# Edge gathers of a graph layer that wait for the landing of the group in front

### Which function is being tuned?

```python
edge_index = jnp.stack([src, dst])
xn = _layernorm(x, axis=-1)
x = x + _L0_gnn_ref(xn, edge_index, ...) + _L0_mix_ref(xn[None], ...)[0]
x = x + _L0_ffn_ref(_layernorm(x, axis=-1)[None], ...)[0]
# _L0_gnn_ref
msg_sum = jax.ops.segment_sum(x[src], dst, num_segments=n)
cnt = jax.ops.segment_sum(jnp.ones_like(dst, dtype=x.dtype), dst, num_segments=n)
mean = msg_sum / jnp.maximum(cnt, 1.0)[:, None]
sage = mean @ W_l.T + b_l + x @ W_r.T
out = jax.nn.relu(jax.nn.relu(sage) @ W_ln.T + x)
# _L0_mix_ref: linear attention of 8 heads (k^T v over all nodes), then an MLP
# _L0_ffn_ref: a shared MLP of width 1024 plus the top 2 of 8 experts of width 1024
```

### Which lines change?

Before its first gather, a group b > 0 now waits until all 7 gathers of group b - 1 of the same iteration have landed. Group 0 has no such wait at its start; instead its second gather waits until its own first one has landed. Two registers, `landed` and `begun`, hold the counts and grow by 16 x 7 with each iteration. `S["const"]` is long reached then.

```diff
--- before.py
+++ after.py
@@ -504,12 +504,20 @@
             group = pool.alloc_register("group")
             pool.reg_mov(group, 2)
             pool.reg_mov(turn16, 16)
+            landed, begun = pool.alloc_register("landed"), pool.alloc_register("begun")
+            pool.reg_mov(landed, 16 * U)
+            pool.reg_mov(begun, 16)
 
             def gather_edges(b):
                 pool.wait_ge(S["const"], 3)
                 pool.wait_ge(S[f"idx{b}"], turn16)
                 pool.wait_ge(S["pass_"], group)
+                if b:
+                    pool.wait_ge(s_row[b - 1], landed)
                 for u in range(U):
+                    if b == 0 and u == 1:
+                        pool.wait_ge(S["const"], 3)
+                        pool.wait_ge(s_row[b], begun)
                     pool.indirect_dma_start(
                         out=ring[b][:, u, 0:D], out_offset=None, in_=xn_d,
                         in_offset=IND(ap=idx_s[b][:, u:u + 1], axis=0)).then_inc(s_row[b], 16)
@@ -519,6 +527,8 @@
                 for b in range(RING):
                     gather_edges(b)
                 pool.reg_add(turn16, turn16, 16)
+                pool.reg_add(landed, landed, 16 * U)
+                pool.reg_add(begun, begun, 16 * U)
 
             with pool.Fori(0, KI) as it:
                 plain((it,))
```

### Where does the old version spend its time?

How to read it: one execution, slowest core, us unless ns; L and a number is a source line. 1 busy time by engine, 2 the same in 40 slices (tenths; PEclk the granted TensorE clock), 3 DMA queues, 4 the chain that set the end, 5 groups by cost and what they waited for, 6 DMA issues and landing times. The chain is left out here.

```text
span 2732.2 us, 51839 instructions
## 1 busy us (share of the span) xinstructions
PE 2347.7 (86%) x12344; PEld 2021.9 (74%) x12345; DVE 1080.5 (40%) x3518; ACT 801.2 (29%) x1897; POOL 1849.2 (68%) x1790
## 2 busy tenths in 40 slices
PE   0688867877789999999999999999999999983998
PEld 0455556666678888888888888888888888873987
DVE  8545533333333334333344334344433334323211
ACT  1233312222223323232332323233232332331332
POOL 2677767777777777777777777777777777720221
PEclk9999978888899999999999999999999999997999
DMA  8333433333345555565555655555565555523764
GB/s 276 85 104 100 121 94 113 107 113 110 113 147 173 167 151 177 144 180 161 156 176 146 180 158 159 172 146 177 142 181 170 144 175 144 176 75 110 230 186 105
DMA packets 256255, 405.92 MB, mean 149 GB/s; under 512 B 70073, under 2 KB 187001, under 8 KB 255578
## 3 DMA queue, kind: packets, MB, share of 16 engines
q0 software_dynamic: 95360, 232.54, 31.1%
q1 hardware_dynamic: 154218, 164.36, 18.6%
q10 hardware_dynamic: 6384, 6.42, 0.7%
HBM read 362.16 MB, written 41.01 MB: 148 GB/s over the span
## 5 line engine op out<-in xcount | busy, mean ns | idle before, releaser
L513 POOL DMA_INDIRECT region<-xn_d,idx_s x1568 | 1556.9, 993 | 553.8 <-issue 465.2
L1386 PE MATMUL p_agg<-region,onehot 128*128 128x258 f32 x3136 | 781.5, 403 | 126.8 <-DMA region<-xn_d,idx_s 112.6
L1386 PEld LDWEIGHTS p_agg<-region,onehot 128*128 128x128 f32 x3136 | 619.5, 201 | 236.7 <-issue 129.7
L1596 PE MATMUL p_h<-wkv_s,region 128*128 128x256 f32 x936 | 263.8, 441 | 91.7 <-ACT wkv_s L662 91.7
L854 DVE TENSOR_TENSOR onehot<-row_s,iota_s 128x896 f32<-128x896 f32 (+1 forms) x225 | 246.1, 1094 | 172.7 <-issue 169.6
L1596 PEld LDWEIGHTS p_h<-wkv_s,region 128*128 128x128 f32 x936 | 201.0, 221 | 139.6 <-issue 106.6
L860 DVE TENSOR_TENSOR late<-late,p_agg 128x258 f32 x176 | 74.6, 424 | 580.1 <-PE p_agg L1386 386.6
L1607 PE MATMUL p_y<-region 128*128 128x256 f32 x1248 | 282.0, 379 | 0.0
L683 ACT ACTIVATE work<-p_h,b1s_s 128x128 f32<-128x128 f32 x392 | 112.0, 368 | 509.2 <-PE p_h L1564 509.2
L1607 PEld LDWEIGHTS p_y<-region 128*128 128x128 f32 x1248 | 236.9, 190 | 32.5
L1570 PE MATMUL p_y<-w2s_s,work 128*128 128x256 f32 x784 | 202.9, 382 | 21.2 <-DVE wkv_s L1072 21.2
(11 more groups left out here) (258 smaller groups left out, 2921.4 us busy)
## 6 DMA issues: line engine op xcount, KB each, us to landing
region<-in_w1p SPq DMA_DIRECT2D x55, 1024.0 KB
region<-in_w2p SPq DMA_DIRECT2D x55, 1024.0 KB
region<-xn_d,idx_s POOLq DMA_INDIRECT x1568
rows_s<-slot_d SPq DMA_DIRECT2D x39, 258.0 KB
region<-in_x SPq DMA_DIRECT2D x7, 896.0 KB, 5.2
xn_d<-region ACTq DMA_DIRECT2D x7, 896.0 KB, 7.2
rows<-in_x SPq DMA_DIRECT2D x49, 128.0 KB, 2.3
xnr_s<-xn_d SPq DMA_DIRECT2D x49, 128.0 KB
```

Source lines behind the costliest of these rows:

```text
L513: pool.indirect_dma_start(out=ring[b][:, u, 0:D], out_offset=None, in_=xn_d, in_offset=IND(ap=idx_s[b][:, u:u + 1], axis=0)).then_inc(s_ro ...
L1386: m = mm(p_agg[b % 2], onehot[:, b % 2, u, :], ring[b][:, u, :], start=u == 0, stop=u == U - 1)
L1596: m = mm(h_wide[j], w1p_s[0][:, c, j * P:(j + 1) * P], xgt_s[:, c, :], start=c == 0, stop=c == KD - 1)
```

### How long did it take before?

| | |
|---|---|
| median of 3 runs | 2740.3 us (2734.23 to 2740.36) |
| profiled execution | 2733.99 us, span 2732.2 us |
| mean granted clock of TensorE | 0.949 |
| PE busy (matmuls) | 2347.7 us, 86% |
| POOL busy (GpSimd) | 1849.2 us, 68% |
| DVE busy | 1080.5 us, 40% |
| ACT busy | 801.2 us, 29% |
| gathers, L513 | 1568, 993 ns each |
| PE at L1386 waiting for gathered rows | 112.6 us, 51 times |

### Did it help?

New time over old: 1.149, so slower.

With the change the kernel takes 3143.9 us (median, 3139.68 to 3150.69) against 2735.6 us of the kernel before in the same runs. The ratio is 1.149, with an interval of 1.148 to 1.151. The forecast was 2990 us with a range of 2920 to 3070: the direction was right, the size was not, and the time lies outside the range.

A forecast was written before the change was run, and what follows sets the result against it. The prediction took GpSimd as the limit or level with it, each bare wait adding time: 64 us early, 137 less 9 plus 38 us late, 30 us first 7 iterations, about 260 us together, giving 2990 us, 8 in 10 between 2920 and 3070.

The forecast's parts named there:

- a sum of 260 us: Whole kernel: the added waits for landings, early, middle and late iterations together, cost about 260 us; no work is removed.
- That GpSimd is the limit: From 270 to 2400 us: GpSimd's busy time plus 0.3 us issue per instruction fills the stretch; GpSimd is limit or level.
- The strongest counter-case: Late iterations: TensorE's own chain sets them, waits vanish; early stage alike, kernel ends at 2735 us; within 0.3% had 0.03.
- the ring's lead: Late iterations, counter-case: a lead of three groups in which the added waits vanish.
- Which waits are bare: Always: behind group 0's first gather and before group 1; before group 2 only early; before group 3 hidden behind scatters.
- the price of a bare wait, 1.95 us: Each bare wait: 3.2 us from gather start to TensorE's use, next gather 1.26 us on, so 1.9 to 2.0 us.
- the 1 us an iteration for the expert's weights: Late iterations: 2 MB of weights load as group 0 is gathered, so landings are later; estimated 38 us in all.
- 137 + 38 - 9 = 166 us: 38 late iterations: 137 us for two bare waits each, 38 us for weights, less 9 us for group 0's rows ahead once.
- the first 7 iterations, priced at 55 us: First 7 iterations: four bare waits each, 7 x 7.8 = 55 us, of which 30 us were taken.
- part is covered there: First 7 iterations: the reason given for taking 30 of the 55 us of bare waits.
- forecast at 64 us: 11 early iterations with TensorE waiting for rows in each group: 3 x 1.95 x 11 = 64 us, all on the path.

### Why the prediction had the direction and missed the size

**The main cause.** GpSimd had next to no spare time before the change: from 76 to 2400 us it issued almost without a gap, mostly a gather every 1.25 us. The change makes it sit out the flight of its own transfers, two to four times in each of 56 iterations. Its idle time for rows in flight went from nothing to 461.7 us. Its iterations went from 36.6 to 46.3 us in the first 7, from 40.2 to 47.1 us in the next 11, which have a node step but no expert, and from 43.0 to 49.7 us in the 38 late ones, which have both. The kernel went from 2736 to 3144 us. With the three waits for the group in front moved ahead of the seventh gather of their group, where the rows have landed, and without the one in group 0, the kernel took 2733.9 us, as before. So neither the wait instructions cost anything nor the order that they still force there; the exposed flight does.

The forecast of 2990 us was a sum of 260 us: 30 for the first 7 iterations, 64 for the next 11, 166 for the 38 late ones. They grew by 67, by 77 and by about 260 us (250 us in 37 of them and 10 us in the last), 405 us with the rest of the span.

**That GpSimd is the limit, and a bare wait (one with nothing else to issue during the flight) is paid nearly in full: right.** The prediction read this from GpSimd's busy time plus 0.3 us of issue per instruction, which fills the stretches from 270 to 2400 us, although its busy share is only 68% on the page. (From 270 to 400 us it fills all but 11 us, one wait for TensorE; and the borders between the three stages lie at 332 and 774 us, not at 270 and 700 us as it read them, which its sum by numbers of iterations does not use.) With the wait behind the first gather alone the kernel took 2849.5 us, 115 us more for 56 waits, 2.1 us each: the wait is 2.2 to 2.7 us long, and a part comes back where GpSimd had waited for something else. In the late iterations that is 0.3 us in which it had waited for TensorE, the size that the prediction took off. The strongest counter-case, that TensorE's own chain sets the late iterations and the waits vanish in the ring's lead, is refuted by the same run: its late iterations grew by 2.0 us, from 42.95 to 44.95 us, though TensorE was about 94% busy there before the change. A lead that absorbed the delays would show as iterations of unchanged length, and none of the three stages has them. That counter-case also gave the gathers a mean of 1.03 us before; this is the mean of all of GpSimd's instructions in the late stretch, additions among them, and its gathers there took 0.99 us.

**Which waits are bare: right but for a remainder.** In the late iterations the ones behind the first gather (+2.4 us) and ahead of group 1 (+4.6 us) are. The ones ahead of groups 2 and 3 lie behind the additions and scatters (+0.5 and -0.2 us); the +0.5 us, which the prediction put at nothing, are 19 us over 37 iterations. In the 11 iterations with a node step but no expert the wait ahead of group 2 is bare too (1.25 to 3.89 us).

**The first step that failed: the price of a bare wait, 1.95 us.** It was read at TensorE, which started 3.2 us after the start of the last gather. GpSimd itself starts its second gather 3.6 to 4.1 us behind the first, so the bare wait there was 2.2 to 2.7 us long by the means of the three stages. Most of this is the receiver of the wait: on the 57 landings for which both engines waited in the kernel after, GpSimd went on 0.4 us after TensorE. Each engine needs its own row for its wait. The Trainium skill, "DMA: Bandwidth & Descriptors", section "Anatomy of one DMA — SWDGE (gpsimd) path", gives a fixed cost of about 2.0 us plus bytes / 436e3 for such a transfer, which makes an estimate of 2.3 us for the 128 KB of a gather. The trace is somewhat above: 2.6 us from the end of the instruction to the next start. By the Trainium skill, "Perfetto Trace Analysis", section "DMA Instruction — SWDGE (GPSIMD)", the instruction's end in a profile is the end of descriptor making, not of the movement; the trace agrees, with 0.95 us of instruction and another 2.6 us until the rows release anything.

**The second step that failed, and the largest: the 1 us an iteration for the expert's weights, in a sum of 4.4 us for each late iteration.** The late iterations grew by 6.76 us, 250 us over 37 of them, where the prediction had 137 + 38 - 9 = 166 us for 38. Most of the difference, 1.9 x 37 = 70 of 84 us, is the wait ahead of group 1. It was priced at 1.95 us plus 1 us for the weights, less the 0.3 us that GpSimd had waited for TensorE at this place, and the distance grew by 4.55 us (1.57 to 6.12 us from start to start), because the 2 MB of expert weights are on the transfer engines in just that window. About 0.4 of the missing 1.9 us is again the price of the bare wait, the other 1.5 us is the weights. With the two loads cut to 128 KB each, and all waits kept, that distance fell to 3.64 us, 2.5 us less, and the kernel took 3066.4 us, 77 us less. The prediction had named this collision and took 38 us for it, half of the 77. It falls on the same place every time: SyncE sends the weights 3 us after the rows of group 3 land, 4.65 us behind the first gather of group 0 on the mean, in either kernel. The page "DMA: Bandwidth & Descriptors" of the Trainium skill, section "Queues, rings and completion order", says that each transfer engine goes round its queues packet by packet; the longer landing next to a second, heavy queue agrees with it, while no run here shows the packets' order.

**The third step that failed: the first 7 iterations, priced at 55 us for four bare waits each, of which only 30 us were taken as "part is covered there".** They grew by 9.63 us each, 67 us in all. All four waits are bare there (+2.7, +2.3, +2.6 and +2.1 us) and GpSimd was the limit there too: its 28 gathers took 36.6 us an iteration, 1.31 us each. The discount had no row behind it. The 11 iterations with a node step but no expert were forecast at 64 us and grew by 77 us: their three bare waits took 2.2, 2.5 and 2.6 us instead of 1.95 us, and group 3 started 0.6 us sooner behind group 2.

**What is not the cause.** TensorE's mean granted clock, between its levels of 1.2 and 2.4 GHz (1.0), fell from 0.949 to 0.901, and its 3136 sum matmuls slowed from 403 to 455 ns each. In the kernel after the clock reads 0.82 from 500 to 800 us, where TensorE is busy 68% of the time, and 1.00, the level of 2.4 GHz, in the 10 us from 1318 us, where it is busy throughout. The fall goes with the new gaps, but no run here takes the two apart. It does not set the time of the iterations: GpSimd's gathers waited 2.1 us in all for TensorE's sums in the kernel after, so the slower TensorE did not reach them. With the wait behind the first gather alone the clock was 0.945 to 0.953, as before, and the kernel was 4.1% slower all the same. TensorE's longer waits for rows (113 to 254 us) and for VectorE at the counting matmul (none to 147 us) are read as one delay in two forms: the rows, and the additions for which VectorE waits, are both issued later by GpSimd.

### What carries over to other kernels?

An engine that issues transfers can be the bottleneck with a busy share of 68%: add its issue time, and look whether its instructions follow each other without a gap. On such an engine avoid a wait for the landing of what it has just issued; the price here was 2.1 to 2.7 us each time, and 4.6 us where another queue moved 2 MB at that moment. If a wait is needed, put it behind enough other issues: the waits for the group in front were free six gathers later.

### What did the runs show that was not expected?

- The flight looks longer from GpSimd than from TensorE: on the same landing GpSimd's next gather started 0.4 us after TensorE's matmul, in one such case 3.57 and 3.16 us behind the start of the gather.
- The wait for the group in front is longer without the wait in group 0 (7.17 us) than with it (6.12 us), and the last gather then starts nearer to the weight loads (7.8 instead of 10.2 us into the iteration). The two parts cost 115 and 326 us alone, and 408 us together.
- Holding back gathers made them little quicker: their mean went from 993 to 979 ns, 21 us over 1568 gathers.
- The granted clock did not go by the gaps alone. With the wait behind the first gather alone, the clock reads 0.99 from 1000 to 2400 us with TensorE busy 91% of the time; in the kernel before it reads 0.97 from 774 to 2363 us with TensorE busy 94%. No run here shows why.
